# Cross-attention: which engine copies the turned probabilities of the remaining 26 keys

## The diff under test

The copy of `prT` leaves VectorE's list, where it was the first instruction of a unit, and comes into ScalarE's, right behind the copy of `pmT`. Its source, target, semaphores and TensorE's program are the same.

```diff
@@ VectorE, cycle @@
                 for q in range(NQ):
                     if q == 3 and tile.j is None and tile.n in (-2, 0):
                         context_low((tile.n + 2) // 2)
-                    if tile.real:
-                        v.wait_ge(pr_turned, tile.t * NQ + q + 1)
-                        v.tensor_copy(prT[q % 2], acc[0][:, REST:REST + P]).then_inc(pr_taken, 1)
                     of_unit = tile if q < 2 else near
                     if of_unit.real:
                         shift(of_unit, (q + 2) % NQ)
@@ ScalarE, cycle @@
                     if tile.real:
                         act.wait_ge(pm_turned, tile.t * NQ + q + 1)
                         act.activation(pmT[q % 2].rearrange("p a b -> p (a b)"), tp[0][:], ACT.Copy).then_inc(pm_taken, 1)
+                        act.wait_ge(pr_turned, tile.t * NQ + q + 1)
+                        act.activation(prT[q % 2], acc[0][:, REST:REST + P], ACT.Copy).then_inc(pr_taken, 1)
                     if q == 0 and last.real:
                         act.wait_ge(o2_turned, last.t + 1)
                         act.activation(o2T, rows_turned, ACT.Copy).then_inc(o2_taken, 1)
```

## The program it belongs to

```python
def _L0_xattn_ref(values, key, query, mask, W_out, b_out):
    HEADS = 16                      # query (2, 1024, 256), key = values (2, 154, 256)
    ...
    energy = jnp.einsum('nqhd,nkhd->nhqk', q, k)
    energy = jnp.where(mask == 0, jnp.float32(-1e+20), energy)
    attn = jax.nn.softmax(energy / np.float32(np.sqrt(D)), axis=3)
    out = jnp.einsum('nhqk,nkhd->nqhd', attn, v).reshape(N, Lq, H * D)
    return out @ W_out.T + b_out
```

## Where the time went without the edit

| | before |
|---|---|
| median of 3 runs | 1416.14 us (1415.52 to 1417.38) |
| the profiled execution's own time | 1411.91 us |
| its span | 1410.3 us |
| TensorE busy with matmuls | 1283.7 us (91% of the span) |
| VectorE busy | 1042.0 us (74%) |
| ScalarE busy | 836.1 us (59%) |
| chain that ended last: TensorE, VectorE, ScalarE | 71%, 12%, 6% |

### One profiled run, no edit

One profiled execution on the slowest core, in us unless ns is written; L12 is line 12 of the kernel. 1 busy time (PEld: TensorE's weight loads), 2 busy tenths in 40 slices (PEclk: granted clock), 3 DMA queues, 4 the chain that ended last, 5 costly groups with the idle time before them and its releaser, 6 DMA issues.

```text
span 1410.3 us, 28634 instructions
## 1 busy us (share of the span) xinstructions
PE 1283.7 (91%) x9118; PEld 1150.7 (82%) x9118; DVE 1042.0 (74%) x2183; ACT 836.1 (59%) x1877; POOL 519.5 (37%) x553
## 2 busy tenths in 40 slices
PE   4699999999999999999689999999688999999997
PEld 2488888888888888888578788777588999999997
DVE  5377777677777777778577777778565888888878
ACT  2377777777777877777443334334333666666651
POOL 4657766666666766664001000000062000000036
PEclk9799999999999999999989999999689999999999
DMA  6201101010101101111421111100334677666645
GB/s 206 79 1 43 32 15 41 30 41 30 36 20 41 30 15 41 30 31 43 135 75 43 42 40 43 42 28 8 123 116 159 221 223 222 217 217 222 222 139 146
DMA packets 120266, 122.97 MB, mean 87 GB/s; under 512 B 20482, under 2 KB 109078, under 8 KB 120086
## 3 DMA queue, kind: packets, MB, share of 16 engines
q1 hardware_dynamic: 116374, 111.81, 25.7%
q0 software_dynamic: 3840, 10.49, 2.4%
HBM read 93.31 MB, written 28.97 MB: 87 GB/s over the span
## 4 chain that ended last, share of the span: by engine, by line
PE 71%; DVE 12%; ACT 6%; issue 5%; POOL 4%; DMA 1%; SPq 0%; DVEq 0%; ACTq 0%; POOLq 0%
PE acc L1521 11%; PE sc L1507 11%; PE acc L1340 11%; PE acc L1306 8%; PE sc L1321 8%; PE tp L1367 8%; PE acc L1459 4%; PE acc L1488 2%; POOL x_sorted L680 2%; PE sc L1406 2%; ACT arena L1108 2%; ACT arena_r L1116 1%; DVE arena_r L762 1%; PE tp L1468 1%; ACT wo_sb L1102 1%
## 5 line engine op out<-in xcount | busy, mean ns | idle before, releaser
L753 DVE TENSOR_REDUCE arena<-sc 128x1 f32<-128x128 f32 (+7 forms) x256 | 191.8, 749 | 76.7 <-PE sc L1324 76.7
L762 DVE TENSOR_TENSOR arena_r<-tp,arena_r 128x512 fp32r<-128x512 f32 (+3 forms) x384 | 201.3, 552 | 41.7 <-ACT arena_r L1116 35.7
L1108 ACT ACTIVATE arena<-sc,arena 128x128 f32<-128x128 f32 (+7 forms) x256 | 190.4, 744 | 22.5 <-DVE arena L753 22.5
L1116 ACT ACTIVATE arena_r<-tp 128x512 fp32r<-128x512 f32 (+3 forms) x384 | 176.6, 492 | 37.8 <-PE tp L1367 31.5
L1321 PE MATMUL sc<-arena_r 128*128 128x512 f32 (+3 forms) x768 | 194.0, 361 | 2.2 <-ACT arena L1108 2.2
L1521 PE MATMUL acc<-arena_r 128*128 128x256 f32 x1488 | 189.3, 288 | 6.8 <-DVE arena_r L995 6.8
L1222 ACT ACTIVATE arena<-sc,b1T 128x256 f32<-128x256 f32 x248 | 104.1, 472 | 153.3 <-PE sc L1507 139.3
L1521 PEld LDWEIGHTS acc<-arena_r 128*128 128x128 f32 x1488 | 184.4, 196 | 7.0 <-issue 7.0
L1367 PE MATMUL tp<-ident,arena 128*128 128x128 f32 x1152 | 176.5, 279 | 12.8 <-DVE arena_r L762 12.8
L1340 PE MATMUL acc<-arena_r 128*128 128x256 f32 (+1 forms) x1280 | 176.3, 284 | 12.3 <-DVE arena_r L762 8.0
L1340 PEld LDWEIGHTS acc<-arena_r 128*128 128x128 f32 x1280 | 161.2, 190 | 16.3 <-DVE arena_r L762 9.2
(11 more groups left out here) (195 smaller groups left out, 2341.6 us busy)
## 6 DMA issues: line engine op xcount, KB each, us to landing
arena<-in_L_ffn_exp_w_dram SPq DMA_DIRECT2D x23, 1024.0 KB, 5.6
arena<-in_L_ffn_exp_w_dram SPq DMA_DIRECT2D x46, 512.0 KB, 3.8
x_sb<-row_inverses SPq DMA_DIRECT2D x32, 256.0 KB, 3.9
attention_out<-x_sb SPq DMA_DIRECT2D x16, 512.0 KB, 2.8
arena<-attention_out SPq DMA_DIRECT2D x16, 512.0 KB, 4.0
x_sorted<-zero_rows SPq DMA_DIRECT2D x46, 128.0 KB, 2.1
arena<-x_sorted SPq DMA_DIRECT2D x23, 256.0 KB, 3.6
y_sorted<-arena SPq DMA_DIRECT2D x23, 256.0 KB, 5.5
```

The source lines that it names most:

```text
L753: v.tensor_reduce(neg_max[:, s % 2:s % 2 + 1], sc[:, (s % 2) * 1024:(s % 2) * 1024 + n], AX.X, ALU.max, negate=True).then_inc(max_done, 1)
L762: v.tensor_tensor(probT_lo[h][:, t0:t0 + m, at], tp[k][:, 0:m * P].rearrange("p (a b) -> p a b", b=P), probT_hi[h][:, t0:t0 + m, at].bitca ...
L1108: act.activation(prob[s % 2][:, 0:n], sc[:, (s % 2) * 1024:(s % 2) * 1024 + n], ACT.Exp, bias=neg_max[:, s % 2:s % 2 + 1], accum_out=row_s ...
L1116: act.activation(probT_hi[h][:, t0:t0 + m, i % 2 * P:(i % 2 + 1) * P], tp[k][:, 0:m * P].rearrange("p (a b) -> p a b", b=P), ACT.Copy).the ...
```

## Timing with the edit

Run time went down by 2.2%.

The kernel after takes 1384.97 us (median of 4 runs, 1383.0 to 1386.9), that before in the same comparison 1416.76 us (1415.52 to 1417.89). The ratio is 0.9776, with a 95% interval of 0.9759 to 0.9793.

What follows compares the result with a forecast made beforehand. The prediction took TensorE, nearly always busy in the cross-attention, as the bound: about 11.5 us from the wait for the copy and 4 ahead of the energies, about 15 in sum, 1416.1 - 15 = 1401 us, range 1394 to 1411.

Steps and rivals of the forecast that it cites:

- the reason that was given: Cross-attention: TensorE, nearly always busy, waits where VectorE is late; copying on ScalarE shortens this, about 15 us in all.
- The wait for the copy: TensorE's wait ahead of the product with the remaining keys: about 11.5 of 18.0 us come back, about 6.5 stay.
- ScalarE's price: ScalarE's copy of 128 columns, estimated at about 0.3 us, with little ahead of it in ScalarE's list.
- the route to a slower kernel: ScalarE's in-order list delays turned-query copies and exponentials; 0.3 us in 16 tiles, about 5 us, 1421 us; slower: chance 0.07.
- The wait ahead of the energies: TensorE's 4.8 us wait, ended by VectorE's subtraction for the next queries' low part; say 4 us go through earlier shifts.
- The sum is about 15 us: Cross-attention: gains from the waits for the copy and ahead of the energies, about 11.5 and 4 us, taken together.

## Review

### Why the prediction was wrong

The kernel got faster for the reason that was given, but by twice the amount: 31.8 us instead of 15, at 1384.97 us, outside the range of 1394 to 1411.

- **The wait for the copy** was forecast to shrink by 11.5 us of 18.0, with 0.4 us left in the third of a tile's four units (q = 2). It shrank by 10.8 us (18.1 to 7.3), with 0.37 us left in the unit looked at. Right.
- **ScalarE's price** was forecast at about 0.3 us a copy, with room for it. It took 0.275 us and began as soon as the turn had ended. Right. Nothing of the route to a slower kernel, in which ScalarE's longer list ends TensorE's waits, showed: of TensorE's waits that ScalarE ended between 730 and 1015 us, 7.1 us were for the moved copy itself and one, of 0.7 us, for another, as before the change.
- **The wait ahead of the energies** was forecast to give 4 of its 4.8 us, because VectorE's shifts would begin some 0.3 us earlier in each unit. It gave 4.2. The size was right, its reason was not: VectorE's list became only 0.16 us shorter by a copy (0.27 us from the norm's last instruction to the shift before, 0.11 after), and its busy time fell by 11.3 us, not 17.3. That the 4 us came all the same was in part luck.
- **"The sum is about 15 us"** is the step that failed. It took the waits for all that there was to gain, and TensorE's own work for fixed. In 14 tiles of the cross-attention TensorE's idle time fell by 13.8 us, as the sum would have it (15 us over 16 tiles is 13.1 over 14), and its busy time fell by another 11.7 us for practically the same matmuls. Before, the granted clock fell from 2.4 to 1.2 GHz in six of the 14 tiles, for about 20 us in all; after, in none. Tiles with a fall were busy for 1.56 us longer than those without, which makes about 9.4 of the 11.7 us; the rest of them is not explained.

The main cause of the measured outcome is thus that TensorE no longer stands still for about 1.1 us in every unit q = 2 but the first, waiting for a copy that VectorE could not begin before its residual and norm; this wait cost its own length, and the falls of the clock followed it, each within 1.6 to 2.3 us of a wait of 1.0 to 1.1 us. Four runs show the parts. With nothing moved, but two useless matmuls put into that wait of the kernel before, the kernel took 1406.11 instead of 1414.95 us, and in its profile the clock of those tiles stayed at 1.00 and they took 9.0 us less: that part is the clock. (The profile is of the fastest of four executions, 1398.85 us; the clock of those tiles in the others is not known.) With the copy on ScalarE, but released only when VectorE came to its old place, the kernel took 1414.24 us: no gain at all. With only the 16 copies of q = 2 moved it took 1392.85 instead of 1413.49 us, about two thirds of the gain. With all copies moved, but VectorE kept at useless work in their place, it took 1398.14 instead of 1413.49 us: about half. So the gain hangs on the early arrival, which brings at least about half of it alone, since VectorE's list was even 0.07 us a unit longer there than before the change (0.34 against 0.27 us); the rest came only with VectorE's shorter list. In the profile of that run TensorE's idle time in 14 tiles was 11.9 us against 8.4 of the kernel after, and its busy time 231.5 against 223.1, with the clock at 1.2 GHz for about 13 us. These falls came after waits of 0.64 and 0.37 us, so the wait of 1.1 us is not the only thing after which the clock falls.

The falls stood in the trace that the prediction was made from: the same 16 instructions of the output projection took 4.33 us in one tile and 3.62 in another, and windows of 1 us show the granted clock at 0.50. The page hardly shows them, as its row of the granted clock has slices of 35 us. The Trainium skill, "TensorE: Matmul & The Clock Gate", section "HAM oscillation — how this bites in real kernels", prices time at the lower clock at half of it; by that, 20 us would make 10 us, an estimate, and the trace agrees, with about 9.4 us of busy time in the falls. The Trainium skill, on the same page, section "A second HAM failure mode: psum-queue depth-cycling", tells of a kernel in which short idle times between groups of matmuls were enough to make the clock swing; the trace agrees, with waits of 1.0 to 1.1 us ahead of the falls before, and no falls in the profiled execution in which those of q = 2 were filled.

The profiled pair differs by 27.3 us and the medians by 31.8, because the profiled execution of the kernel before took 1411.91 us, less than any execution timed in that comparison. The kernel before varies with its clock: of seven executions in a later comparison the shortest took 1410.31 us at a mean granted clock of 0.968, the longest 1418.99 at 0.959. That the missing 4.5 us are further falls is likely, but not shown, as there is no trace of those executions. Also open is why the clock fell in six tiles and not in the eight others, which had the same wait.

### What to carry to other kernels

Where TensorE waits a little in every round of a stage that is otherwise full, look at the granted clock of that stage in fine windows before you price the wait: two rounds with the same instructions but different lengths give the price of a fall, and it comes on top of the wait. A copy for which TensorE waits should stand in the list of an engine that is idle when its input is ready; what counted here is what stood ahead of it there, as the copy took about as long on either engine (289 and 275 ns). To tell whether waits hold the clock down, fill them with useless matmuls and change nothing else, and look at the clock of more than one execution.

### What the runs showed of the hardware

Work added to TensorE made the kernel faster: 32 matmuls of 128x256 whose results nobody reads took 0.58% off (ratio 0.9942, interval 0.9919 to 0.9965). And a wait with a semaphore raised by VectorE between two instructions is not free, though what it waited for had long been done: with the two, the shift began 0.21 us after the start of the instruction ahead of it, without them 0.11 us. Which of the two costs it was not measured.
